# A third score tile, a reordered prologue, and residual products ahead of attention 1, in a two-layer convolution and attention kernel

## The diff under test

- `WARM`: fewer matmuls on zeros: none any more ahead of the low-rank products and the group norm's mean in the prologue, 1 instead of 6 ahead of attention 0, none instead of 6 ahead of attention 1; 2 are new ahead of the transposition of q in layer 1. The 5 (before 6) of the prologue's `xn` stand ahead of the wait for the weights, not behind it.
- Prologue: the statistics of image 0 read PSUM, ScalarE copies image 1 first, and the four aggregations stand together; `lora` is zeroed to 128 rows (its slices then span 128 partitions) and loaded after `chan_consts`; group norm is applied chunk by chunk over both images, and `project_q` begins when the first chunk is there.
- Attention: a third tile for the scores (`bank_c[:, 1]`), so the products with the values have one tile instead of two, and scores are issued three heads ahead instead of two; `add_max` comes before the next scores, not after.
- End of layer 0: `x` is put into the sum of image 1 before the last values, together with that of image 0. The loads for the convolutions wait until the operands of attention 0 have landed.
- Between the convolutions and attention 1: another order on TensorE, VectorE and ScalarE (below), squares in halves and laid out by head for q and k, the relative loads before those of k.
- Layer 1: the residual products of both images are made ahead of attention 1 and copied to SBUF (`y_ahead`), where before image 0's two were made during and after the last products of attention; the sums with the projection are then all on VectorE.

```diff
-WARM = {"start": 8, "low rank": 2, ("mean", 0): 2, ("var", 0): 3, ("xn", 0): 6, ("early", 0): 2, ("rel", 0, 0): 0, ("rel", 0, 1): 0, ("aug", 0): 6,
+WARM = {"start": 8, ("mean", 0): 0, ("var", 0): 2, ("xn", 0): 5, ("early", 0): 2, ("rel", 0, 0): 0, ("rel", 0, 1): 0, ("aug", 0): 1,
         ("max", 0): 6,
-        ("mean", 1): 0, ("var", 1): 4, ("mean", 2): 0, ("var", 2): 0, ("xn", 1): 0, ("conv", 0): 0, ("conv", 1): 0, ("ln", 0): 0, ("ln", 1): 0, ("rel", 1, 0): 2, ("rel", 1, 1): 0,
-        ("aug", 1): 6, ("max", 1): 6}
+        ("mean", 1): 0, ("var", 1): 4, ("mean", 2): 0, ("var", 2): 0, ("xn", 1): 0, ("conv", 0): 0, ("conv", 1): 0, ("ln", 0): 2, ("ln", 1): 0, ("rel", 1, 0): 0, ("rel", 1, 1): 0,
+        ("aug", 1): 0, ("max", 1): 6}
...
-    steps = [("scores", 0, 0), ("scores", 0, 1), ("scoresT", 0, 0)]
+    heads = G * NH
+    steps = [("scores", 0, 0), ("scores", 0, 1), ("scoresT", 0, 0), ("scores", 0, 2)]
     for n in range(G * PAIRS):
         i, p = divmod(n, PAIRS)
         for m in range(2):
-            if n < G * PAIRS - 1:
-                steps += [("scores", *divmod(2 * n + 2 + m, NH))]
             steps += [("bias", i, 2 * p + m)]
+            if 2 * n + 3 + m < heads:
+                steps += [("scores", *divmod(2 * n + 3 + m, NH))]
         if n < G * PAIRS - 1:
             steps += [("scoresT", *divmod(n + 1, PAIRS))]
         else:
-            if layer:
-                steps += [("residual", 0, 0)]
-            else:
-                steps += [("sum", 0, 0), ("project", 0, 0)]
+            steps += [("project", 0, 0), ("project", 0, 1)] if layer else [("sum", 0, 0), ("sum", 1, 0), ("project", 0, 0)]
         if n >= 2 and n % 2 == 0:
             steps += [("values", *divmod(n // 2 - 1, QUADS))]
     steps += [("values", 1, 2)]
...
-        steps += [("project", 0, 1), ("project", 0, 2), ("sum", 1, 0), ("project", 1, 0), ("project", 1, 1), ("mean", 0, 0), ("project", 1, 2),
+        steps += [("project", 0, 1), ("project", 0, 2), ("project", 1, 0), ("project", 1, 1), ("mean", 0, 0), ("project", 1, 2),
                   ("var", 0, 0), ("mean", 1, 0), ("var", 1, 0), ("biases", 0, 0), ("early", 0, 0), ("early", 0, 1)]
     else:
-        steps += [("residual", 0, 1)]
-        steps += [("project", i, q) for i in range(G) for q in range(QUADS)]
+        steps += [("project", 0, 2)] + [("project", 1, q) for q in range(QUADS)]
...
+USES_A += [("ahead", i) for i in range(G)] + attention_uses_a(1)
...
+NUM_A = {}
+TILE_A = {}
+for use in USES_A:
+
+
+    if use[0] == "scores":
+        TILE_A[use] = (NH * use[2] + use[3] + 2 * use[1]) % 3
+    else:
+        TILE_A[use] = sum(other[0] != "scores" for other in NUM_A) % 2
+    NUM_A[use] = sum(TILE_A[other] == TILE_A[use] for other in NUM_A)
...
-            return bank_c[:, quad % 2, 0:T]
+            return bank_c[:, 0, 0:T]
...
-            return bank_a[NUM_A[use] % 2]
+            return bank_a[TILE_A[use]] if TILE_A[use] < 2 else bank_c[:, 1]
...
             sp.dma_start(head_consts[:], a["head_consts"]).then_inc(x_loaded, 16)
-            sp.dma_start(lora[:], a["lora"]).then_inc(lora_loaded, 16)
             sp.dma_start(chan_consts[:], a["chan_consts"]).then_inc(consts_loaded, 16)
+            sp.wait_ge(lora_padded, 1)
+            sp.dma_start(lora[0:LORA], a["lora"]).then_inc(lora_loaded, 16)
...
+            sp.wait_ge(aug_loaded[1], 16 * MOVES)
...
             load_rel(1, 0, 0)
+            load_rel(1, 1, 0)
             load_k_high(1, 0)
             load_k_low(1, 0)
-            load_rel(1, 1, 0)
...
+                if i == 0 and n == 0 and layer:
+                    pe.wait_ge(centred_ready, 6)
...
-                if quad >= 2:
-                    pe.wait_ge(attn_taken, quad - 1)
+                if quad >= 1:
+                    pe.wait_ge(attn_taken, quad)
...
-            def project_q(c):
-                use = ("qk", 0, c)
-                a_wait_free(pe, use)
+            def project_q():
                 for k in range(2):
-                    ins = mm(tile_a(use)[0:CK, 0:G * T], w_qk0[:, k, 0, c, :], xn[:, :, k, :],
-                             start=(k == 0), stop=(k == 1))
-                ins.then_inc(a_full_of(use), 1)
+                    pe.wait_ge(xn_ready, k + 1)
+                    for c in range(2):
+                        use = ("qk", 0, c)
+                        if k == 0:
+                            a_wait_free(pe, use)
+                        ins = mm(tile_a(use)[0:CK, 0:G * T], w_qk0[:, k, 0, c, :], xn[:, :, k, :],
+                                 start=(k == 0), stop=(k == 1))
+                        if k:
+                            ins.then_inc(a_full_of(use), 1)
...
-            keep_warm(bank_c[:, 0], WARM["low rank"])
             pe.wait_ge(lora_loaded, 16)
             for n in range(2):
                 low_rank(n)
             pe.wait_ge(consts_loaded, 16)
             group_norm_mean(0, 0, G)
             group_norm_var(0, 0, G)
+            keep_warm(bank_b[1][:, 0], WARM["xn", 0])
             pe.wait_ge(w_ready, 1)
-            a_wait_free(pe, ("qk", 0, 0))
-            keep_warm(tile_a(("qk", 0, 0)), WARM["xn", 0])
-            pe.wait_ge(xn_ready, G)
-            for c in range(2):
-                project_q(c)
+            project_q()
...
+            channels(0)
             convolve(2, (0,))
-            channels(0)
+            relative(1, 0)
+            relative(1, 1)
+            channels(1)
             convolve(2, (1,))
-            relative(1, 0)
-            channels(1)
-            relative(1, 1)
             pe.wait_ge(out_w_ready, 1)
-            for z in range(2):
-                project_residual(1, z)
+            for i, z in itertools.product(range(G), range(2)):
+                project_residual(i, z)
             attention(1)
...
-                    ins = v.bn_stats(stats[:, 2 * i + c], sum_tile(i, c) if layer else xT[:, i, c])
-                    if layer:
-                        ins.then_inc(sum_read, 1)
+                        v.bn_stats(stats[:, 2 * i + c], sum_tile(i, c)).then_inc(sum_read, 1)
+                    else:
+                        if c == 0:
+                            (a_wait_done if i else a_wait_full)(dve, ("xT", i))
+                        v.bn_stats(stats[:, 2 * i + c], xT[:, i, c] if i else tile_a(("xT", i))[0:CK, c * T:(c + 1) * T]
+                                   ).then_inc(x_read, 1)
                 if layer:
                     dve.wait_ge(sum_read, 2 * i + 2)
-                else:
-                    link(ins)
+                    aggregate(range(2 * i, 2 * i + 2))
+
+            def aggregate(chunks):
...
-                for i in range(i0, i0 + n):
-                    if layer:
-                        dve.wait_ge(xT_taken, 2 * i + 2)
-                    for c in range(2):
+                if layer:
+                    dve.wait_ge(xT_taken, 2 * i0 + 2)
+                else:
+                    for i in range(n):
+                        a_wait_done(dve, ("xT", i))
+                for outer in range(2 if n > 1 else 1):
+                    for inner in range(2):
+                        i, c = (inner, outer) if n > 1 else (i0, inner)
                         ins = v.tensor_scalar(xn[:, i, c], xT[:, i, c], gm[:, 2 * i + c:2 * i + c + 1],
                                               rstd[:, 2 * i + c:2 * i + c + 1], ALU.subtract, ALU.mult)
                     ins.then_inc(xn_ready, 1)
...
-                    a_wait_done(dve, ("ahead", 1))
-                    for z in range(2):
-                        y_wait(dve, 1, z, True)
-                        v.tensor_tensor(y_tok[:, 1, z], y_tile(1, z), y_ahead[:, z], ALU.add).then_inc(y_done_of(1, z), 1)
+                    for i in range(G):
+                        a_wait_done(dve, ("ahead", i))
+                        for z in range(2):
+                            y_wait(dve, i, z, True)
+                            v.tensor_tensor(y_tok[:, i, z], y_tile(i, z), y_ahead[:, i, z], ALU.add
+                                            ).then_inc(y_done_of(i, z), 1)
...
             channel_sums(0)
             centre(0)
+            variance(0)
             channel_sums(1)
-            variance(0)
+            scale(0)
             centre(1)
-            scale(0)
             variance(1)
+            relative(1, 0, (0,))
             scale(1)
+            relative(1, 0, (1,))
+            relative(1, 1, (0,))
+            for i in range(G):
+                channels_k(i)
+            relative(1, 1, (1,))
+            for i in range(G):
+                channels_low_k(i)
             channel_sums(2)
-            relative(1, 0)
-            channels_k()
-            relative(1, 1)
             centre(2)
             attention(1)
...
-                act.wait_ge(centred_ready, 2 * t + 2)
-                if t >= 2:
-                    act.wait_ge(ln_rstd_ready, t - 1)
```

(96 more changed lines are left out.)

48 lines of the change are left out of this document (17 added, 31 removed).

## The program it belongs to

```python
# x: (16, 14, 14, 192) float32; 12 heads of 16 channels; 196 tokens to an image
x = x + L0(_gn(x))    # group norm over 32 groups
x = x + L1(_gn(x))

def L0(x):            # attention with low-rank additions to q and v
    qkv = x @ qkv_w.T + qkv_b
    q += x @ la_q.T @ lb_q.T;  v += x @ la_v.T @ lb_v.T
    attn = softmax(scale * q @ k.T + rel_h[..., :, None] + rel_w[..., None, :])
    return (attn @ v) @ proj_w.T + proj_b

def L1(x):            # q, k, v are pooled by a depthwise 3x3 convolution
    q, k, v = split(x @ w_qkv.T + b_qkv)
    q = layer_norm(dwconv3x3(q, w_pool_q), g_q, b_q)     # the same for k and v
    attn = softmax(scale * q @ k.T + rel_h[..., :, None] + rel_w[..., None, :])
    return (attn @ v + q) @ w_proj.T + b_proj
```

## Where the time went without the edit

| | before |
|---|---|
| time, median of 2 runs | 118.12 us |
| the profiled execution's own time | 117.72 us |
| its span on the slowest core (core 1) | 115.4 us |
| spans of the 8 cores | 113.0 to 115.4 us |
| TensorE (matmuls) busy | 107.4 us, 93% |
| VectorE busy | 71.8 us, 62% |
| ScalarE busy | 54.3 us, 47% |
| GpSimd busy | 23.1 us, 20% |
| DMA, mean busy share by the windows of 10 to 15 us, 35 to 45 us | 0.07, 0.87 |
| granted TensorE clock, cores 1 and 7 / the other six | 0.985 / 1.000 |

### Its profile

The page is one execution under the profiler, slowest core; times in us unless marked ns, Lnnn a source line. Parts: engine busy times, 40 slices in busy tenths (PEclk is TensorE's granted clock), DMA queues, the critical chain, the costliest instruction groups (busy, mean ns, idle before and its releaser), DMA issues.

```text
span 115.4 us, 2449 instructions; the slowest of 8 cores (113.0 to 115.4 us)
## 1 busy us (share of the span) xinstructions
PE 107.4 (93%) x961; PEld 89.3 (77%) x961; DVE 71.8 (62%) x193; ACT 54.3 (47%) x94; POOL 23.1 (20%) x34
## 2 busy tenths in 40 slices
PE   5998999989999999999899997999949999999990
PEld 2554469976988889798599996999829888887880
DVE  5457644475958998564710279478829598887410
ACT  4025439571456666432333056764563756556120
POOL 8990033000002220320000000060015621013100
PEclk9997699999999999999999999999999999999999
DMA  2895003556847889100000000015666510000011
GB/s 61 202 204 172 0 0 103 174 165 203 210 145 190 279 237 236 46 0 3 0 6 0 0 0 0 6 53 154 197 185 187 169 52 3 0 6 0 0 50 55
DMA packets 6950, 10.82 MB, mean 94 GB/s; under 512 B 843, under 2 KB 6109, under 8 KB 6940
## 3 DMA queue, kind: packets, MB, share of 16 engines
q1 hardware_dynamic: 6940, 10.68, 33.2%
HBM read 4.66 MB, written 0.30 MB: 43 GB/s over the span
## 4 chain that ended last, share of the span: by engine, by line
PE 88%; DVE 4%; ACT 2%; issue 2%; DVEq 0%
PE bank_a L516 10%; PE bank_c L559 8%; PE bank_b L504 8%; PE bank_b L538 8%; PE bank_b L527 7%; PE bank_b L467 5%; PE bank_b L712 5%; PE bank_a L467 5%; PE bank_c L712 3%; PE bank_a L567 3%; PE bank_a L576 2%; PE bank_b L692 2%; PE bank_a L692 2%; PE bank_a L607 2%; PE bank_b L607 2%
## 5 line engine op out<-in xcount | busy, mean ns | idle before, releaser
L876 DVE TENSOR_REDUCE neg_max<-bank_a 98x2 fp32r<-98x392 f32 x48 | 24.6, 553 | 7.8 <-PE bank_a L516 7.5
L1073 ACT ACTIVATE probs<-bank_b 98x784 f32<-98x784 f32 x24 | 19.8, 827 | 13.3 <-PE bank_b L538 13.3
L516 PE MATMUL bank_a<-k_aug,q_aug 128*98 128x196 f32 x96 | 18.2, 274 | 1.8 <-issue 1.6
L538 PE MATMUL bank_b<-ident_r,neg_max 98*98 98x196 f32 x96 | 16.6, 258 | 0.0
L516 PEld LDWEIGHTS bank_a<-k_aug,q_aug 128*98 128x98 f32 x96 | 12.1, 164 | 5.5 <-issue 2.6
L1224 POOL TENSOR_TENSOR attn<-attn,sums 128x196 f32<-128x196 f32 x11 | 6.7, 612 | 41.8 <-DVE sums L894 41.8
L527 PE MATMUL bank_b<-q_aug,k_aug 128*98 128x196 f32 x96 | 12.9, 256 | 0.0
L538 PEld LDWEIGHTS bank_b<-ident_r,neg_max 98*98 98x98 f32 x96 | 12.2, 164 | 0.6 <-DVE neg_max L876 0.6
L527 PEld LDWEIGHTS bank_b<-q_aug,k_aug 128*98 128x98 f32 x96 | 10.6, 164 | 0.0
L559 PE MATMUL bank_c<-probs,v_aug 128*32 128x196 f32 x192 | 10.5, 335 | 0.0
L504 PE MATMUL bank_b<-full,rel_w 96*84 96x56 f32 x112 | 10.2, 256 | 0.0
(11 more groups left out here) (126 smaller groups left out, 175.4 us busy)
## 6 DMA issues: line engine op xcount, KB each, us to landing
conv_w<-in_conv_w SPq DMA_DIRECT2D x3, 771.8 KB
q_aug<-rel SPq DMA_DIRECT2D x16, 128.6 KB
q_aug<-high SPq DMA_DIRECT2D x8, 147.0 KB
k_aug<-high SPq DMA_DIRECT2D x8, 147.0 KB
q_aug<-low SPq DMA_DIRECT2D x4, 147.0 KB
k_aug<-low SPq DMA_DIRECT2D x4, 147.0 KB
w_qkv<-in_w_qkv SPq DMA_DIRECT2D x1, 432.0 KB
w_o_all<-in_w_o SPq DMA_DIRECT2D x1, 384.0 KB
```

The source lines that it names most:

```text
L516: ins = mm(tile_a(use)[0:HALF, z * T:(z + 1) * T], q_aug[:, n // 2, i, n % 2, z * HALF:(z + 1) * HALF], k_aug[:, n // 2, i, n % 2, :], sta ...
L538: ins = mm(dst[:, :, z * HALF:(z + 1) * HALF], neg_max[:, i, n, z:z + 1].to_broadcast([HALF, HALF]), ident_r[:].unsqueeze(1).to_broadcast( ...
L876: v.tensor_reduce(neg_max[:, i, 2 * p + m], tile_a(use)[0:HALF, 0:2 * T].rearrange("p (z t) -> p z t", z=2), AX_X, ALU.max, negate=True).t ...
L1073: s.activation(probs[0:HALF, pair % PROBS].rearrange("p m z t -> p m (z t)"), tile_b(use)[0:HALF, :, 0:2 * T], ACT.Exp).then_inc(b_done_of ...
```

## On the chip

New time over old: 0.996, so close to no change.

| | before | changed |
|---|---|---|
| time, median | 118.12 us (42 runs) | 117.62 us (43 runs) |
| ratio | | 0.996, 95% interval 0.9943 to 0.9978 |
| the profiled execution's own time | 117.72 us | 116.89 us |
| its span on the slowest core | 115.4 us (core 1) | 114.7 us (core 2) |
| spans of the 8 cores | 113.0 to 115.4 us | 111.7 to 114.7 us |

The kernel became 0.4% faster, 0.5 us where 4.9 were forecast. (The comparisons leave disturbed executions out; the highest single times of both kernels, over 125 us, are such.)

The account below looks back on a forecast made before the run. TensorE was taken to bound the kernel, with 88% of the chain of waits; 1.5 + 0.6 + 0.8 + 0.5 + 1.5 = 4.9 us off 118.12 us gave 113.2 us, range 111.3 to 115.6.

Parts of the forecast that it names:

- the fourth of the sum: Between convolutions and attention 1: image 0's residual products fill TensorE's 1.55 us hole, q's relative terms come forward; 0.5 us saved.
- the other side, at 119 us: Fewer fillers drop every core's clock longer, image 1's loads come late; prologue and attention gains lost, 1.5 us paid; 119 us.
- Prologue: Prologue: fillers ahead of the weights' wait, first product on half the input, 1.5 us; mean's filler gone, earlier statistics, 0.6 us.
- Third score tile: Attention, both layers: a third tile lets scores run further ahead of the maxima, VectorE being nearly full; 0.8 us saved, estimated.
- End: End of layer 1: of two residual products behind the last scores, only the one before the last projections counts fully; 1.5 us.

## Review

### Why the prediction missed

**The main cause of the outcome.** Prologue, attention 0 and the end gained some 3.7 us, and the new order between the convolutions and attention 1 gave nearly all of it back. With the old order there and nothing else undone the kernel took 113.49 us, 4.1 us less than the 117.62 us of the changed kernel. The order does two things: it brings k's operands late, and it leaves TensorE standing in two places (0.6 us ahead of k's transposition, 2.3 to 2.5 us ahead of attention 1) where its granted clock then falls from 1.00 to 0.50. With fillers (matmuls on zeros) put into both places and the order kept, no core fell and the kernel took 114.86 us: some 2.8 of the 4.1 us are the clock, some 1.4 the late operands.

**The step that failed** was the fourth of the sum: "the residual products of image 0 move into that hole, and the order brings q's relative terms forward: 0.5 us saved". The hole was a wait for the loads of the operands: in the kernel before without its 6 fillers ahead of attention 1 it measured 2.9 us and ended with the load of q's relative terms. Work put into such a wait doesn't move its end. With the old order and the residual products in it, attention 1 still started 28.8 us after the first products of layer 1 that make q, k and v of tokens, as before (28.7), so this half of the step was worth nothing there; the residual products saved time only at the end, where another term counts them. The other half cost time. The last operands had been q's relative terms, and they did come forward (done by VectorE 0.75 us earlier), but with these ahead, k's became the last. ScalarE squares k behind q's affine step and rounding, and VectorE waits for q's relative terms before it scales k, so k was transposed about 1.6 us later; and the loads of k, which the new order puts behind all relative ones, were issued 3.0 us later (26.0 us after the first of those products instead of 23.0). Attention 1 started after 30.5 us instead of 28.7: +1.8 us on the five cores with a full clock up to there instead of -0.5. With fillers in both places, moving k's squares and scaling ahead took 1.0 us of this off again. That the order of the loads made the other 0.6 us is likely, but no run put it back alone. The hole stayed too: residual products filled 2 us more of TensorE, but its gap ahead of attention 1 was 2.3 us (core 4) where it had been 1.4 us behind the fillers.

**The clock** was named only as the way in which the time would end on the other side, at 119 us, and it was taken for something that fewer fillers do. The terms named for it don't make that sum either: with the 1.5 and 0.6 us of the prologue and the 0.8 us of attention lost, and 1.5 us paid, 118.12 us becomes 117.6. That this is the time measured is chance, for prologue and attention 0 kept their gains. The mechanism was half right. The kernel before without its 6 fillers took 120.58 us, with all cores at half clock where attention 1 starts. But with the old order and the residual products ahead, the same 6 fillers could go at no cost (113.49 us without, 113.80 us with): the two further residual products are real work in their place. It took the new order to bring the fall back on every core. What it costs is set by the worst core: in the profiled execution five cores stood at half clock for about 3.5 us, three for 10 to 14 us, and these were the slowest. In all 27 executions of the changed kernel that the comparison uses and whose cores were read, the slowest core is one with a mean clock between 0.935 and 0.956.

The Trainium skill, "TensorE: Matmul & The Clock Gate", section "Part 1: The HAM clock gate", says that the clock has two rates, 1.2 and 2.4 GHz, and that the recent activity of the array chooses between them. The traces agree on the two rates: the granted clock is 0.50 or 1.00, and the same pair of residual matmuls takes 0.65 or 0.33 us. They agree on the activity as far as fillers in the same waits held the clock: 114.86 us with them, 117.62 us without.

**The other terms.** Prologue: 2.1 us were forecast (1.5 for the fillers behind the wait, 0.6 for the mean and the statistics). On the mean of the cores the first score came 1.5 us earlier, on the latest core 2.5 (27.8 to 25.3), mostly because core 1 had been at 0.50 from 10 to 14 us before and no core was now. The forecast had read its sum from that one core, and it took core 7 for another that was slow in this stage; core 7 was at 0.50 from 85.5 to 89 us, at the start of attention 1. Third score tile: 0.8 us were forecast for both layers; attention 0 became 0.5 us shorter. Attention 1, from its first score to its last maxima product, took 19.2 us before (20.5 us on the core whose clock fell there) and between 19.1 and 19.85 us in the kernel with the old order, where every core waits 0.3 to 1.15 us inside it for the relative terms of image 1. In the kernel with the new order, fillers in both places and k's squares and scaling ahead, seven cores have no such wait and take 18.5 us. So the tile and the new order of the scores can give 0.7 us there too (no run separates the two), which late loads of image 1 took back; that these would be late was part of the way to 119 us. VectorE was not what held it: in attention 0 of the changed kernel (core 4, 27 to 43 us) it was busy 14.0 of 16 us, TensorE all 16.0. End: 1.5 us were forecast, 1.75 measured (10.0 to 10.2 us before, 8.2 to 8.4 after, the same on every core).

The sum of 4.9 us would have been about right for the kernel with the old order (4.7 us by the medians on one chip, 118.16 to 113.49). That is partly luck: on cores with a full clock throughout, the spans shrank by some 3 us only (113.0 to 114.0 before, 110.1 to 111.3 then), and the rest comes from clock falls that the slowest core had before and none has then. One execution of the kernel before in which all eight cores had a mean clock of 1.000 took 116.54 us, on another chip, 3.05 us more than the 113.49 us.

### What to carry to other kernels

When the last of several operands is brought forward, work out from the timeline which becomes the last, through every engine and every load queue on its way; here moving k's steps on ScalarE and VectorE ahead took back 1.0 of 1.6 us. Before work is put into a wait, ask what ends the wait: if it is a load, the work is hidden, but what follows starts no earlier. Where real work replaces fillers, measure the gap that is left in TensorE's stream and the granted clock on every core, not the mean busy share: 93% busy stood beside a clock of one half. On eight cores the kernel takes the time of the core with the longest fall, so a stop that slows some cores only costs as much as one that slows all.

### What was not expected of the hardware

A stop of 0.6 us was enough for the clock to fall, behind 56 products of 56 columns: on 3 of 8 cores in the changed kernel's profile, on 5 of 8 with fillers ahead of attention 1 alone, on none with two filler matmuls in its place. Longer waits elsewhere did less: a gap of 0.9 to 1.0 us ahead of attention 1, behind relative terms and residual products, in the kernel with the old order, made no core fall, nor did waits of up to 1.3 us between the scores of attention 1 in that kernel and in the one with fillers in both places. Behind the 6 fillers a gap of 1.5 us was followed by a fall on one core of eight. Gaps of 2.3 to 2.5 us there (changed kernel, the five cores still at full clock) and of 2.9 to 3.1 us (the kernel before without those fillers, all eight) made every core fall. So the length of the stop alone does not order these cases. What tells the cores apart that run the same program with the same stop stays open; no run here varied it.
